# Causal mask on PE, values two steps behind exp, casts held back and a row list built on the chip, in an attention and mixture-of-experts layer on eight cores

## The chip, the cores and the metric

The kernel runs on one Trainium2 chip, as one program on all 8 cores. The cores don't talk to each other: each takes half of the rows of one of four sequences. The metric is device time in microseconds of the slowest core. Engines are named as in the profile: PE (matmuls), PEld (its weight loads), ACT (ScalarE), DVE (VectorE), POOL (GpSimd) and SP (SyncE, whose queue here only moves data). POOL's transfers go through one software queue (q0 in the profile), SP's through a hardware queue (q1).

## The reference, cut to what matters

```python
def _L0_attn_ref(x, w_kv_down, w_kv_up, w_q, w_out):   # x: [4, 4096, 1024], normalised
    kv = (x @ w_kv_down) @ w_kv_up                      # 1024 -> 128 -> 2048
    k, v = (kv[..., :HD], kv[..., HD:])                 # 16 heads of 64
    q = (x @ w_q).reshape(Bx, Tx, N_HEAD, HEAD_SIZE)
    att = jnp.einsum('bqhd,bkhd->bhqk', q, k) * scale
    att = jnp.where(causal, att, -jnp.inf)
    att = jax.nn.softmax(att, axis=-1)
    return jnp.einsum('bhqk,bkhd->bqhd', att, v).reshape(Bx, Tx, HD) @ w_out

def _L0_ffn_ref(...):                                   # x: rows, normalised again
    shared_out = jax.nn.silu(x @ shared_gate_w.T) * (x @ shared_up_w.T) @ shared_down_w.T
    routing_weights = jax.nn.softmax(x @ router_weight.T, axis=-1)
    _, top_idx = jax.lax.top_k(corrected, 6)            # 6 of 32 experts, weights normalised
    ...                                                 # each expert: silu(gate) * up, then down
    out = jnp.einsum('teh,te->th', y, combine) + shared_out

x = x + _L0_attn_ref(_layernorm(x), ...)
x = x + _L0_ffn_ref(_layernorm(x), ...)
```

## The kernel before

A core owns 2048 rows (every second tile of 128 of its sequence) and also reads the other 2048, for keys and values. Order is written out by hand on each engine, with counted semaphores between them; an engine does its list strictly in order. The stages are:

**First norm** (`att_*`, lines 206 to 396). Eight batches of four tiles of 128 rows. SP loads the tiles into `xstage` (eight buffers), DVE takes statistics, ACT scales into `p`, PE transposes into `pbt`, DVE evicts (L368), PE multiplies by `w_kv_down` and DVE evicts `latT`. DVE first writes constants into the key, query and value buffers (L348 to L355). POOL loads `w_q` after 8 normalised tiles.

**Casts** (`att_pool`). After the 20th normalised tile (`pa_xn`) POOL starts to copy all expert weights from f32 in HBM to bf16 in HBM: first `wsb` (the shared expert), then 64 transfers, two for each of 32 experts (`wgu`, `wdn`), at most four at a time. All stand on POOL's queue ahead of anything that POOL does later.

**Attention.** Eight passes of two heads, 72 steps each (576 in all). A step takes one or two key tiles against 512 queries. PE makes scores (L273) into one of two halves of `pbS`, ACT takes exp into one of four `p` buffers (L342), DVE multiplies the diagonal pieces by a 0/1 mask (L444), and PE multiplies by the values (L290) one step behind. The next pass's keys, queries and values are projected in between (L245 to L259) and evicted by DVE. The projections of the first pass come before the first step. When the last pass begins, SP loads 16 residual tiles of `x` into `xst` (L206), and after attention the shared weights `wsh` (L633).

**Output projection and second norm** (L698 on): four batches of four tiles; DVE adds the residual (L917) and takes statistics, ACT scales, PE transposes, DVE evicts.

**Shared expert, router and row list.** For four blocks of 512 rows PE does eight hidden blocks (gate L735, up L745; `shared_gu`), DVE multiplies (`shared_mul`, L944), and PE projects down (L760), DVE adds (L951). During the first block of rows DVE computes for each row and choice a position `posu` in a list ordered by expert, padded to blocks of 128. POOL then writes the row numbers into a list in HBM by 96 indirect transfers of 128 numbers (L1154), at most 12 under way; SP reads the list back (L643), PE transposes it (L784), and DVE turns it into `idsb`, which rules the gathers of rows. Weights of expert blocks are gathered into seven slots by POOL (L1161, L1168), once all casts are done.

**Routed blocks** (L794 to L850, 127 blocks) and the **combine** (L1139, L1218) end the kernel.

Of the kernel before, what the change touches and what calls it, by code (L numbers as in the profile page):

```python
# [20 lines left out]
I32 = mybir.dt.int32  # L21
# [35 lines left out]
IPP = 72  # L57


def _projection():  # L60
    tiles = [("k", c) for c in range(8)]
    for c in range(4):
        tiles += [("q", c), ("v", 2 * c), ("m", c), ("v", 2 * c + 1)]
    subs = []
    for n, (kind, c) in enumerate(tiles):
        parts = 4 if kind == "q" else 1
        for s in range(parts):
            subs.append((n, kind, c, s, s == parts - 1))
    return tiles, subs


def build_nc():
# [7 lines left out]
    d_idf = nc.dram_tensor("identf", [128, 128], F32, kind="ExternalInput").ap()  # L80
# [9 lines left out]
    d_fill = nc.dram_tensor("idfill", [NBLK, 128], F32, kind="ExternalInput").ap()  # L90
# [5 lines left out]
    d_ids = nc.dram_tensor("ids", [NBLK * 128, 1], F32, kind="Internal").ap()  # L96
# [21 lines left out]
    pbuf = [at(f"p{i}", 65536 + 2048 * i, 1024, BF16) for i in range(4)]  # L118
    absq = at("absq", 106496, 512, BF16)
# [23 lines left out]
    mcount, c = [], 0  # L143
    for it in ITS:
        c += 1 if MASKED[it[4]] else 0
        mcount.append(c)
# [3 lines left out]

    c_id = sem("c_id")
    c_msk = sem("c_mask")
# [6 lines left out]
    fill_done = sem("fill_done")  # L159
# [17 lines left out]
    d_msk = sem("d_msk")  # L177
# [31 lines left out]
    def att_pe():  # L209
# [28 lines left out]
        def project(p, k):  # L238
            n, kind, c, s, last = SUBS[k]
            out = pj[n % 2]  # L240
            seq = 24 * p + n
            if s == 0 and seq >= 2:
                TEN.wait_ge(pj_ev, seq - 1)
# [8 lines left out]
            elif kind == "m":  # L252
                TEN.wait_ge(k_mx, p + 1)
                TEN.wait_ge(pj_ev, seq - 1)
                ins = TEN.matmul(out[0:65, 0:512], kmx[:, 0:65], absq[:], start=True, stop=True)
# [8 lines left out]
        def scores(g):  # L264
            p, h, quarter, u, kind, j, first, last = ITS[g]
            if g % IPP == 0:
                TEN.wait_ge(pj_ev, 24 * (p + 1))
# [3 lines left out]
            for ks, dj, w, off in PIECES[kind]:  # L271
# [4 lines left out]
                                 start=True, stop=True)  # L276
            ins.then_inc(s_done, 1)

        def values(g):
            p, h, quarter, u, kind, j, first, last = ITS[g]  # L280
            if MASKED[kind]:
                TEN.wait_ge(d_msk, mcount[g])
            else:
                TEN.wait_ge(a_exp, g + 1)
# [3 lines left out]
            for m, (ks, dj, w, off) in enumerate(PIECES[kind]):  # L288
                col = (ks * 16 + j + dj) * 192 + h * 64
                ins = TEN.matmul(obank[u % 2][:, 512 - w:512], vb[p % 2][:, col:col + 128],  # L290
                                 pbuf[g % 4][:, off:off + w], start=(first and m == 0), stop=(last and m == n - 1))
# [5 lines left out]
        for k in range(NSUB):  # L297
            project(0, k)
        TEN.wait_ge(c_ones, 1)
        scores(0)  # L300
        scores(1)
        for g in range(NIT):
            if g + 2 < NIT:
                scores(g + 2)
            if g >= 1:
                values(g - 1)
# [3 lines left out]
        values(NIT - 1)  # L310
# [3 lines left out]
    def att_act():  # L314
# [14 lines left out]
        SCA.wait_ge(pa_tp, 32)  # L329
        for g in range(NIT):  # L330
            p, h, quarter, u, kind, j, first, last = ITS[g]
            SCA.wait_ge(s_done, g + 1)
            if g >= 4:
                SCA.wait_ge(v_av, g - 3)
            src = pbS[:, (g % 2) * 1024:(g % 2 + 1) * 1024]
            if kind == "diag1":
                SCA.activation(out=pbuf[g % 4][:].rearrange("p (s k) -> p s k", s=2)[:, :, 0:384],
                               in_=src.rearrange("p (s k) -> p s k", s=2)[:, :, 0:384],
                               func=AF.Exp).then_inc(a_exp, 1)
            else:  # L340
                w = 768 if kind == "diag2" else 1024
                SCA.activation(out=pbuf[g % 4][:, 0:w], in_=src[:, 0:w], func=AF.Exp).then_inc(a_exp, 1)  # L342

    def att_dve():
        VEC.memset(eps[:], 1e-5)
        VEC.memset(kmx[:], 0.0)
        for s in range(2):
            VEC.memset(kaug[s][1][0:64, :], 0.0)  # L348
            VEC.memset(qaug[s][1][0:64, :], 0.0)
            VEC.memset(kaug[s][0][64:65, :], 1.0)  # L350
            VEC.memset(vb[s][:].rearrange("p (t c) -> p t c", c=192)[:, :, 64:128], 1.0)
        VEC.drain()
        for s in range(2):
            VEC.memset(kaug[s][1][0:1, :], 1.0)
        VEC.drain().then_inc(c_ones, 1)  # L355
# [20 lines left out]
        for b in range(8):  # L376
# [9 lines left out]
            if b >= 2:  # L386
                evict_lat(b - 2)
# [7 lines left out]
            for it in range(4 * b, 4 * b + 4):  # L395
                evict_xT(it)
        evict_lat(6)
        evict_lat(7)

        def evict_projection(p, n):  # L400
# [5 lines left out]
            if kind == "k":  # L406
                VEC.tensor_copy(kaug[p % 2][0][lo, cols], src[lo, 0:512])
                VEC.tensor_copy(kaug[p % 2][1][hi, cols], src[hi, 0:512])
# [900 lines left out]
```

## Time and profile before

| | |
|---|---|
| median of 3 runs | 2492.82 us (2492.16 to 2547.69) |
| the profiled execution, device time | 2499.5 us |
| its span, core 7, the slowest | 2498.5 us |
| spans of the eight cores | 2452.0 to 2498.5 us |
| PE / DVE / ACT / POOL busy | 69% / 48% / 34% / 24% |
| chain that ended last | PE 49%, DMA 14%, DVE 14%, another core or an unknown queue 7%, issue 6%, ACT 4% |
| matmuls | 9373 |

The shares are means over stages with different limits. The page's 40 slices of 62.5 us show it: DMA is busy at nine tenths or more from the third slice to the eighteenth and moves 109 to 122 GB/s there for the most part, PE is idle in slices four and five, and the routed blocks are the long run of nines at the end of PE's row. Below, "span" is time from the first to the last instruction of a core; the device time is 1.0 us more.

### The profile page before, as it was taken

The page shows a single profiled execution, that of the slowest core. Times are in us where ns is not written, and L with a number is a line of the kernel's source. Part 1 is how long each engine was busy: PE and PEld are TensorE (multiplying, and loading weights), DVE is VectorE, ACT ScalarE, POOL GpSimd, SP SyncE. Part 2 cuts the span into 40 slices and gives each one's busy share as a digit, 9 for nine tenths or more (in the row PEclk, how much of TensorE's full clock was granted, in tenths as well). Part 3 has the DMA queues.
Part 4 walks back from the last instruction along what each step waited for, and adds up shares of the span by engine and source line. Part 5 has one row for each costly group of instructions (what it writes and reads, how often), then busy time and mean ns, then how long its engine had stood idle before and what let it go on. Part 6 is the DMA issues. An engine that isn't in the chain of part 4 may idle for free.

```text
span 2498.5 us, 33759 instructions; the slowest of 8 cores (2452.0 to 2498.5 us)
## 1 busy us (share of the span) xinstructions
PE 1727.6 (69%) x9373; PEld 832.0 (33%) x9373; DVE 1194.6 (48%) x2194; ACT 843.9 (34%) x928; POOL 602.9 (24%) x646
## 2 busy tenths in 40 slices
PE   1400269789789789956778528999999999994000
PEld 1200024334334334323433214555555554552000
DVE  6510376876876876525662102333333333332556
ACT  1300028668668668822200002222222222221000
POOL 0000000000000000000043424454454444454542
PEclk9655569889889889978889868999999999997555
DMA  5899999999999999994099516888888888746997
GB/s 134 181 119 120 113 111 122 109 109 112 109 109 110 110 109 109 119 131 148 35 93 74 58 36 210 286 287 287 280 277 298 288 287 280 235 140 202 323 333 276
DMA packets 108039, 428.95 MB, mean 172 GB/s; under 512 B 42193, under 2 KB 42832, under 8 KB 96032
## 3 DMA queue, kind: packets, MB, share of 16 engines
q0 software_dynamic: 71984, 295.48, 64.2%
q1 hardware_dynamic: 35888, 131.31, 19.2%
q8 instruction: 97, 1.59, 0.3%
q14 instruction: 70, 0.57, 0.1%
HBM read 749.61 MB, written 194.89 MB: 378 GB/s over the span
## 4 chain that ended last, share of the span: by engine, by line
PE 49%; DMA 14%; DVE 14%; another core or an unknown queue 7%; issue 6%; ACT 4%; DVEq 4%; POOL 2%; ACTq 0%; POOLq 0%; SPq 0%
PE pbB L835 9%; PE pbB L841 9%; PE pbS L814 9%; DMA ids<-tab,posu 7%; PE pbS L273 6%; PE pbB L290 5%; DMA cb<-ys,posu 5%; ACT p L342 3%; PE pbt L794 2%; PE pbt L249 2%; DVE ls L456 2%; PE pbS L698 2%; POOL cb L1218 2%; DVE cb L1139 1%
## 5 line engine op out<-in xcount | busy, mean ns | idle before, releaser
L342 ACT ACTIVATE p<-pbS 128x1024 bf16<-128x1024 f32 (+1 forms) x512 | 494.1, 995 | 237.4 <-PE pbS L273 229.2
L290 PE MATMUL pbB<-p,v 128*128 128x512 bf16 (+3 forms) x1280 | 353.5, 369 | 62.8 <-DVE p L444 62.7
L273 PE MATMUL pbS<-q,k 65*128 65x512 bf16 (+7 forms) x1280 | 355.8, 370 | 5.6 <-ACT p L342 2.8
L885 ACT ACTIVATE ysb<-pbS,wsc 128x1024 f32<-128x1024 f32 x127 | 141.4, 1113 | 430.9 <-PE pbS L814 377.4
L1117 DVE TENSOR_TENSOR hmb<-pbB,hss 128x512 bf16<-128x512 f32 x127 | 87.9, 692 | 400.5 <-PE pbB L841 311.4
L835 PE MATMUL pbB<-wbytes,xT 128*128 x1016 | 241.4, 380 | 6.8 <-DVE xT L1109 2.1
L814 PE MATMUL pbS<-wbytes,hTb 128*128 x1016 | 240.0, 379 | 1.0 <-DVE hTb L1133 1.0
L841 PE MATMUL pbB<-wbytes,xT 128*128 x1016 | 240.0, 379 | 0.0
L1168 POOL DMA_INDIRECT wbytes<-wdn,idxw x126 | 124.5, 988 | 305.4 <-DVE wsc L1128 276.7
L231 PE MATMUL pbt<-idn,p 128*128 128x128 bf16 x256 | 26.5, 274 | 244.7 <-ACT p L325 243.6
L290 PEld LDWEIGHTS pbB<-p,v 128*128 128x128 bf16 x1280 | 123.7, 101 | 211.2 <-issue 112.0
L506 POOL DMA_DIRECT2D wgu<-wallg x32 | 16.0, 501 | 636.4 <-DMA wgu<-wallg 636.4
L1139 DVE TENSOR_TENSOR cb<-cb 128x1024 f32<-128x1024 f32 x96 | 117.6, 1225 | 103.6 <-DMA cb<-ys,posu 63.3
L273 PEld LDWEIGHTS pbS<-q,k 65*128 65x128 bf16 (+1 forms) x1280 | 117.0, 102 | 149.9 <-issue 104.7
L1154 POOL DMA_INDIRECT ids<-tab,posu x96 | 95.1, 991 | 296.2 <-DVEq L1051 192.9
L893 ACT ACTIVATE hss<-pbB 128x512 bf16<-128x512 f32 x127 | 75.8, 597 | 203.4 <-PE pbB L835 184.3
L1161 POOL DMA_INDIRECT wbytes<-wgu,idxw x126 | 124.8, 990 | 74.0 <-DMA yout<-xst 37.4
L841 PEld LDWEIGHTS pbB<-wbytes,xT 128*128 128x128 bf16 x1016 | 99.5, 98 | 120.2 <-issue 0.6
L1175 POOL DMA_INDIRECT xl<-xn,idsb x127 | 122.2, 963 | 49.6 <-issue 41.8
L835 PEld LDWEIGHTS pbB<-wbytes,xT 128*128 128x128 bf16 x1016 | 98.1, 97 | 102.7 <-issue 16.2
L1109 DVE COPY xT<-pbt 128x1024 bf16<-128x1024 bf16 x127 | 87.8, 691 | 81.4 <-PE pbt L794 68.2
L814 PEld LDWEIGHTS pbS<-wbytes,hTb 128*128 128x128 bf16 x1016 | 94.3, 98 | 91.2 <-issue 1.2
(161 smaller groups left out, 2089.0 us busy)
## 6 DMA issues: line engine op xcount, KB each, us to landing
wgu<-wallg POOLq DMA_DIRECT2D x32, 2048.0 KB, 58.3
ys<-ysb SPq DMA_DIRECT2D x127, 512.0 KB
wdn<-walld POOLq DMA_DIRECT2D x32, 1024.0 KB, 58.0
xstage<-xown SPq DMA_DIRECT2D x16, 512.0 KB, 8.0
xstage<-xoth SPq DMA_DIRECT2D x16, 512.0 KB, 12.2
xst<-xown SPq DMA_DIRECT2D x16, 512.0 KB, 101.0
yout<-xst SPq DMA_DIRECT2D x16, 512.0 KB, 2.7
cb<-yout SPq DMA_DIRECT2D x16, 512.0 KB, 11.2
```

The source lines that it names most:

```text
L273: ins = TEN.matmul(pbS[:, (g % 2) * 1024 + off:(g % 2) * 1024 + off + w], kaug[p % 2][h][0:rows, col:col + 128], qaug[p % 2][h][0:rows, (q ...
L290: ins = TEN.matmul(obank[u % 2][:, 512 - w:512], vb[p % 2][:, col:col + 128], pbuf[g % 4][:, off:off + w], start=(first and m == 0), stop= ...
L342: SCA.activation(out=pbuf[g % 4][:, 0:w], in_=src[:, 0:w], func=AF.Exp).then_inc(a_exp, 1)
L814: ins = TEN.matmul(pbS[:, y0 + n * 512:y0 + (n + 1) * 512], hTb[:, (i % 2) * 512 + c * 128:(i % 2) * 512 + (c + 1) * 128], w_cols(i, 2 * ( ...
L835: ins = TEN.matmul(pbB[:, 0:512], xT[:, xt0 + cc * 128:xt0 + (cc + 1) * 128], w_cols(i, 2 * cc * 1024), start=(cc == 0), stop=(cc == 7))
L841: ins = TEN.matmul(pbB[:, 512:1024], xT[:, xt0 + cc * 128:xt0 + (cc + 1) * 128], w_cols(i, 2 * (cc * 1024 + 512)), start=(cc == 0), stop=( ...
L885: SCA.activation(out=ysb[:, (i % 2) * 1024:(i % 2 + 1) * 1024], in_=pbS[:, (i % 2) * 1024:(i % 2 + 1) * 1024], func=AF.Copy, scale=wsc[:, ...
L1139: ins = VEC.tensor_tensor(out=cb[:, b0:b0 + 1024], in0=cb[:, b0:b0 + 1024], in1=cb[:, b0 + (k + 1) * 1024:b0 + (k + 2) * 1024], op=ALU.add)
L1154: GPS.indirect_dma_start(out=d_ids[:, :], out_offset=bass.IndirectOffsetOnAxis(ap=posu[:, t * 6 + k:t * 6 + k + 1], axis=0), in_=tab[:, 18 ...
L1161: GPS.indirect_dma_start(out=wsl[:, s * WROW:s * WROW + 8192], out_offset=None, in_=d_wgu[:, :], in_offset=bass.IndirectOffsetOnAxis(ap=id ...
L1168: GPS.indirect_dma_start(out=wsl[:, s * WROW + 8192:(s + 1) * WROW], out_offset=None, in_=d_wdn[:, :], in_offset=bass.IndirectOffsetOnAxis ...
L1175: GPS.indirect_dma_start(out=xlf[:, b * ROWP // 2:(b * ROWP + ROW) // 2], out_offset=None, in_=d_xn[:, :], in_offset=bass.IndirectOffsetOn ...
```

## The change

It has these parts:

- the constants in the key, query and value buffers are written by POOL, not DVE;
- in the first norm DVE evicts a batch's transposes after the next batch's statistics;
- the casts start after the 26th normalised tile instead of the 20th;
- the first pass's projections are ordered anew and their evictions shared by ACT and DVE, the values by ACT alone, after the first two scores;
- the mask is added to the scores on PE: after each masked piece one more matmul of the identity with a mask of 0 and -30000; DVE's multiplications go;
- the values are taken two steps behind exp (`LAG = 2`), with five `p` buffers (`NP = 5`);
- the row list is made on the chip: DVE makes two one-hot tiles for each of the 96 groups of 128 numbers and PE sums their products in PSUM; the 96 transfers, the list in HBM and its transpose go;
- a gather of weights waits for the casts it needs instead of all, and SP's first load of weights for the two casts of expert 0.

```diff
+LAG = 2
+NP = 5
...
+                if MASKED[kind]:
+                    c0 = (g % 2) * 1024 + off
+                    ins = TEN.matmul(pbS[:, c0:c0 + 128], idn[:], msk[:, ks * 128:(ks + 1) * 128],
+                                     start=False, stop=True)
...
-            if MASKED[kind]:
-                TEN.wait_ge(d_msk, mcount[g])
-            else:
-                TEN.wait_ge(a_exp, g + 1)
+            TEN.wait_ge(a_exp, g + 1)
...
-        GPS.dma_start(out=d_ids.rearrange("(b p) o -> b (p o)", p=128), in_=d_fill[:, :]).then_inc(fill_done, 16)
-        GPS.wait_ge(pa_xn, 20)
+        GPS.wait_ge(pa_xn, 26)
...
+    def cast_wait(eng, e):
+        for q in range(4):
+            if 2 * e + 1 >= q:
+                eng.wait_ge(pre[q], 16 * ((2 * e + 1 - q) // 4 + 1))
+
+    def list_part(j):
+        return range(max(5 * (j - 12), 0), max(min(5 * (j - 11), 96), 0))
...
+        def list_mm(j):
+            for n in list_part(j):
+                TEN.wait_ge(r_oh, n + 1)
+                TEN.matmul(pbt[:, 0:256].bitcast(F32)[:, 0:NBLK], ohl[n % 4][:], ohb[n % 4][:, 0:NBLK],
+                           start=(n == 0), stop=(n == 95)).then_inc(r_acc, 1)
...
         for tb in range(4):
             for hc in range(8):
                 shared_gu(tb * 8 + hc)
+                list_mm(tb * 8 + hc)
...
+        def list_rows(j):
+            for n in list_part(j):
+                if n >= 4:
+                    VEC.wait_ge(r_acc, n - 3)
+                VEC.tensor_scalar(out=ohl[n % 4][:], in0=tab[:, 208:336], scalar1=lanf[:, n:n + 1],
+                                  scalar2=tab[:, 185 + n // 6:186 + n // 6], op0=ALU.is_equal, op1=ALU.mult)
+                VEC.tensor_scalar(out=ohb[n % 4][:], in0=tab[:, 208:336], scalar1=blkf[:, n:n + 1],
+                                  scalar2=None, op0=ALU.is_equal).then_inc(r_oh, 1)
...
         for tb in range(1, 4):
             for hc in range(8):
                 shared_mul(tb * 8 + hc)
+                list_rows(tb * 8 + hc)
...
-        GPS.wait_ge(r_pos, 1)
-        GPS.wait_ge(fill_done, 16)
-        for t in range(16):
-            for k in range(6):
-                n = t * 6 + k
-                if n >= 12:
-                    GPS.wait_ge(disp[n % 12], 16 * (n // 12))
-                GPS.indirect_dma_start(
-                    out=d_ids[:, :],
-                    out_offset=bass.IndirectOffsetOnAxis(ap=posu[:, t * 6 + k:t * 6 + k + 1], axis=0),
-                    in_=tab[:, 185 + t:186 + t], in_offset=None).then_inc(disp[n % 12], 16)
-
         def gu_gather(j):
             s = j % NSLOT
+            if j < 32:
+                cast_wait(GPS, j)
...
-        for q in range(4):
-            GPS.wait_ge(pre[q], 16 * 16)
         GPS.wait_ge(r_tab, 1)
```

Where instructions stand, first on POOL from the start of the program. Before, its loads and casts follow each other:

```order
L485 DMA wkvd_sb<-wkvd 128x8x128
L487 DMA wkvu_sb<-wkvu 128x2048
L488 DMA wrr<-wrT 128x8x32
L491 DMA wq_sb<-wq 128x8x1024
L493 DMA ids<-idfill 16x1016
L495 DMA wsb<-wshr 192x16384
L506 DMA wgu<-wallg 64x16384
L506 DMA wdn<-walld 32x16384
```

Now the constants stand between the third load and that of `w_q` (`k`, `q` and `v` are the key, query and value buffers):

```order
L517 DMA wrr<-wrT 128x8x32
L520 MEMSET k_46 64x4096
L521 MEMSET q_50 64x2048
L523 MEMSET k_45 1x4096
L525 MEMSET v_60 128x32x64
L520 MEMSET k_48 64x4096
L521 MEMSET q_52 64x2048
L523 MEMSET k_47 1x4096
L525 MEMSET v_61 128x32x64
L528 MEMSET k_46 1x4096
L528 MEMSET k_48 1x4096
L531 DMA wq_sb<-wq 128x8x1024
```

Ten memsets moved ahead of `w_q`, and so of every cast. On PE in the shared expert, second block of 512 rows, hidden blocks 12 and 13 (gate and up, eight matmuls each), there was before only

```order
L735 MATMUL pbS<-yT,wsh 128x512 x8
L745 MATMUL pbS<-yT,wsh 128x512 x8
L735 MATMUL pbS<-yT,wsh 128x512 x8
L745 MATMUL pbS<-yT,wsh 128x512 x8
```

and now (`ohl`, `ohb` are the one-hot tiles)

```order
L779 MATMUL pbS<-yT,wsh 128x512 x8
L789 MATMUL pbS<-yT,wsh 128x512 x8
L798 MATMUL pbt<-ohb_127,ohl_123 128x127
L798 MATMUL pbt<-ohb_128,ohl_124 128x127
L798 MATMUL pbt<-ohb_129,ohl_125 128x127
L798 MATMUL pbt<-ohb_130,ohl_126 128x127
L798 MATMUL pbt<-ohb_127,ohl_123 128x127
L779 MATMUL pbS<-yT,wsh 128x512 x8
L789 MATMUL pbS<-yT,wsh 128x512 x8
```

Five list matmuls now stand behind each of the last 20 hidden blocks, ahead of the next block's gate (in the last one there is one).

## Rows read from the trace of the kernel before

**Rows 1.** View of the cores: core, span, mean granted clock of TensorE.
```profile
core 5: 2471.2 us, clock 0.849
core 7: 2498.5 us, clock 0.847
```
**Rows 2.** Stretches: length, busy of PE, PEld, DVE, ACT, POOL, granted clock, DMA share, GB/s.
```profile
435.50:529.50 94.00, 80.97 (x398) 36.06 (x396) 69.73 (x127) 67.81 (x73) 3.48 (x7) 0.89 1.01 111
...
1000.70:1072.70 72.00, 67.85 (x318) 26.97 (x317) 34.94 (x67) 65.70 (x71) 2.49 (x5) 0.95 0.99 118
...
1123.00:1210.00 87.00, 56.18 (x433) 32.17 (x434) 48.86 (x86) 21.01 (x21) 0.00 (x0) 0.81 0.39 135
1210.00:1494.00 284.00, 187.71 (x801) 80.57 (x799) 92.15 (x188) 21.02 (x34) 97.17 (x98) 0.83 0.61 56
1508.00:2281.00 773.00, 758.09 (x4564) 391.63 (x4564) 271.53 (x635) 217.21 (x254) 361.33 (x369) 1.00 0.78 259
```
**Rows 3.** POOL in order of time: start, length, instruction, idle before and its releaser.
```profile
106.38 0.55 POOL L495 DMA_DIRECT2D wsb<-wshr  x1 [44.09 <-ACT p L325]
```
**Rows 4.** The tile `wdn`: its casts, first and last start, and time to landing.
```profile
L506 POOL DMA_DIRECT2D wdn<-walld x32: 497/497/522, 107.4 to 1065.9; - x32
...
DMA to landing us min/median/max: 56.6/58.0/123.5
```
**Rows 5.** DVE in order of time, last batch of the first norm.
```profile
279.69 1.29 DVE L380 BATCH_NORM_STATS2 ast<-xstage 128x6 f32<-128x512 f32 x2 [33.39 <-DMA xstage<-xoth]
```
**Rows 6.** DVE in order of time, residual additions after attention.
```profile
1113.06 1.23 DVE L917 TENSOR_TENSOR xst<-pbS,xst 128x1024 f32<-128x1024 f32 x1 [27.53 <-DMA xst<-xown]
```
**Rows 7.** Stretches, columns as in rows 2: first loads, and the end of the casts.
```profile
10.00:20.00 10.00, 0.00 (x0) 0.00 (x0) 8.36 (x4) 0.00 (x0) 0.00 (x0) 1.00 1.05 257
1120.00:1140.00 20.00, 10.68 (x44) 4.21 (x42) 10.42 (x18) 4.93 (x5) 0.00 (x0) 0.83 1.01 334
```
**Rows 8.** Line 917: least, median and most ns, first and last start.
```profile
L917 DVE TENSOR_TENSOR xst<-pbS,xst x16: 1171/1225/1226, 1083.2 to 1191.3; 128x1024 f32<-128x1024 f32 x16
```
**Rows 9.** First norm in order of time: last memset, two batches, transposes.
```profile
32.53 3.47 DVE L354 MEMSET k<- 1x4096 bf16 x1 [0.80 <-issue]
...
49.23 4.84 DVE L380 BATCH_NORM_STATS2 ast<-xstage 128x6 f32<-128x512 f32 x8
...
61.85 1.06 PE L231 MATMUL pbt<-idn,p 128*128 128x128 bf16 x16
...
94.50 4.83 DVE L380 BATCH_NORM_STATS2 ast<-xstage 128x6 f32<-128x512 f32 x8
```
**Rows 10.** Who waited for whom, 400 to 1000 us: total us, times, longest.
```profile
PE pbB L290 <- DVE p L444: 52.8, 40, 3.3
```
**Rows 11.** PE in order of time, shared expert to the first routed block.
```profile
1209.82 1.89 PE L735 MATMUL pbS<-yT,wsh 128*128 128x512 bf16 x8
1211.54 1.89 PE L745 MATMUL pbS<-yT,wsh 128*128 128x512 bf16 x8
...
1284.41 3.57 PE L745 MATMUL pbS<-yT,wsh 128*128 128x512 bf16 x8 [4.03 <-DVE smidn L944]
...
1477.59 0.45 PE L784 MATMUL pbt<-idfn,idl 127*128 127x127 f32 x1 [49.62 <-DMA idfn<-identf]
1477.83 15.60 PE L760 MATMUL pbB<-wsh,smidn 128*128 128x512 bf16 x64
...
1508.42 3.56 PE L835 MATMUL pbB<-wbytes,xT 128*128 x8 [1.05 <-DVE xT L1109]
```
**Rows 12.** Groups by line and form, 1200 to 1500 us: busy, mean ns, idle before.
```profile
L944 DVE TENSOR_TENSOR smidn<-pbS,hss 128x512 bf16<-128x512 f32 x32 | 22.0, 692 | 85.1 <-PE pbS L745 73.8 <-remote 4.6 <-issue 3.4
...
L1082 DVE SCALAR_TENSOR_TENSOR slotf<-rel3f,tab 128x127 f32<-128x127 f32 x4 | 0.9, 282 | 0.0
...
L1076 DVE TENSOR_SCALAR idxf<-ebf,tab 128x127 f32<-128x127 f32 x1 | 0.3, 278 | 0.0
```
**Rows 13.** Line 835 on core 5: first and last start.
```profile
L835 PE MATMUL pbB<-wbytes,xT x1016: 376/379/634, 1469.9 to 2236.9; 128*128 x170
```

More of the change, by code:

```diff
@@ L57 @@
 IPP = 72
+LAG = 2
+NP = 5
 def _projection():
     tiles = [("k", c) for c in range(8)]
-    for c in range(4):
-        tiles += [("q", c), ("v", 2 * c), ("m", c), ("v", 2 * c + 1)]
+    tiles += [("q", 0), ("q", 1), ("m", 0), ("q", 2), ("m", 1), ("q", 3), ("m", 2), ("m", 3)]
+    tiles += [("v", c) for c in range(8)]
     subs = []
@@ L290, in values @@
                 ins = TEN.matmul(obank[u % 2][:, 512 - w:512], vb[p % 2][:, col:col + 128],
-                                 pbuf[g % 4][:, off:off + w], start=(first and m == 0), stop=(last and m == n - 1))
+                                 pbuf[g % NP][:, off:off + w], start=(first and m == 0), stop=(last and m == n - 1))
             ins.then_inc(v_av, 1)
@@ L304, in att_pe @@
                 scores(g + 2)
-            if g >= 1:
-                values(g - 1)
+            if g >= LAG:
+                values(g - LAG)
             if g // IPP < 7:
@@ L309, in att_pe @@
                     project(g // IPP + 1, k)
-        values(NIT - 1)
+        for g in range(NIT - LAG, NIT):
+            values(g)
         TEN.wait_ge(w_out, 16)
@@ L394, in att_dve @@
             VEC.drain().then_inc(pa_rstd, 1)
[L395 to L398, printed above, removed]
+            if b >= 1:
+                for it in range(4 * b - 4, 4 * b):
+                    evict_xT(it)
+        for it in range(28, 32):
+            evict_xT(it)
+        for b in range(5, 8):
+            evict_lat(b)
         def evict_projection(p, n):
@@ L489, in att_pool @@
                       in_=d_wrT.rearrange("(g p) n -> p g n", p=128)).then_inc(wr_in, 16)
+        for s in range(2):
+            GPS.memset(kaug[s][1][0:64, :], 0.0)
+            GPS.memset(qaug[s][1][0:64, :], 0.0)
+            GPS.drain()
+            GPS.memset(kaug[s][0][64:65, :], 1.0)
+            GPS.drain()
+            GPS.memset(vb[s][:].rearrange("p (t c) -> p t c", c=192)[:, :, 64:128], 1.0)
+        GPS.drain()
+        for s in range(2):
+            GPS.memset(kaug[s][1][0:1, :], 1.0)
+        GPS.drain().then_inc(c_ones, 1)
         GPS.wait_ge(pa_xn, 8)
@@ L594, in build_nc @@
     x1_out = [sem(f"x1_out{g}") for g in range(3)]
-    disp = [sem(f"disp{q}") for q in range(12)]
+    r_oh = sem("r_oh")
+    r_acc = sem("r_acc")
     slot_in = sem("slot_in")
@@ L1181, in slot_gather @@
             dn_gather(j)
-        for q in range(4):
-            GPS.wait_ge(pre[q], 16 * 16)
         GPS.wait_ge(r_tab, 1)
```

171 lines of the change are left out of this document (94 added, 77 removed).

## The prediction

> **What bounds the kernel now.** I read the view of the cores, then busy time in stretches, then the chain of waits, and last the order of time on each engine around each long idle time. The span is 2498.5 us on core 7 [rows 1]; the device time of that execution is 2499.5, and the median of the runs is 2492.8, 6.7 lower, which I take off at the end.
>
> In stretches [rows 2] the core does: first norm and projections up to 344 us, attention to about 1080, output projection and second norm to 1210, shared expert with router and row list to 1494, 127 blocks of the routed experts from 1508 to 2281, and the combine. The blocks need 773 us at a granted clock of 1.00 with PE busy 758 us of them; nothing there changes but a few waits on POOL.
>
> The reader should look at the DMA column. Through attention (second pass and last pass in the rows) it is full at 111 to 118 GB/s: these are the casts of the weights, 65 transfers on POOL's queue. The first is issued at 106.4 [rows 3]; the last at 1065.9, and one takes 58.0 us to land [rows 4], so they end at about 1124. While they run, the queue of SP barely moves. In the first norm DVE waits for four tiles of 512 KB one after the other, 33.4 us for the last, and works 1.3 us on each [rows 5]: one tile per 35 us, 15 GB/s. After attention the residual tiles meet the same: DVE gets two, then idles 27.5 us for the third [rows 6]. In the slice that begins when the casts end 334 GB/s move [rows 7], and only then do most of the 16 tiles flow; the last is added at 1191.3 [rows 8].
>
> So two things set the time between 106 and 1210: **the end of the casts**, and what must be done after it. Attention in between ends only some 40 us before the casts do.
>
> **The change part by part.**
>
> *First norm, memsets and projections.* The memsets leave DVE (the last begins at 32.5), x is read at once, and evictions come one batch later. Batches now start 15 us apart (the rows at 49.2 and 94.5 are three batches apart) [rows 9]. With the evictions under ACT's work I take 6.6 us of statistics and reciprocals plus 4 us of evictions, 10.7 us, and a start at some 14 us for the first scale; that puts the 26th normalised tile at 81 us. The tiles up to there and w_q are 20 MB: 78 us at 257 GB/s, the best slice of the start [rows 7]. At today's pace of 15 us a batch it would be 107. I take 88 us for the first cast, against 106.4, nearer to the first bounds. POOL's memsets (32,768 elements a partition) cost 28 us at DVE's 3.47 us for 4096 [rows 9]; they are hidden up to 88 us, that is up to three times that price, and beyond it they delay the casts one for one. The four starved tiles are nearly all in before the casts begin, so exp starts near 150 instead of 344.
>
> *Masks on PE, values two steps behind, five buffers.* A pass of 72 steps takes 94 us, the last one without projections 72, and ACT has 66 to 68 us of exp in each [rows 2]. PE waits 52.8 us in 6.4 passes for masks [rows 10], about 8 a pass; 64 mask matmuls a pass at 66 ns (16 transposes of the same size take 1.06 us [rows 9]) add 4. I take 83 us a pass, bounds 74 and 96. Attention then ends near 810, and the residual loads, released one pass before the end, start near 731.
>
> All of this is **worth nothing by itself**: its cover is the casts, which hide up to 300 us of it. It moves two things alone.
>
> *(a) The end of the casts.* Their length is 1124 - 106.4 = 1017.6 us. SP's tiles now run beside them for 380 us instead of some 290. With a tile moving at 15 GB/s the total is 118 instead of 111 GB/s [rows 2], so the casts may lose 8 of 111 at worst, 7 us in those 90; I add 3 us, between that and nothing. End: 88 + 1018 + 3 = 1109 instead of 1124, a gain of 15. Bounds: first cast at 80 to 110, so a gain of 23 to a loss of 7.
>
> *(b) What is left after it.* From 731 to 1109 at 35 us a tile 10.7 residual tiles land, against 3.5 before (released near 1000, at the start of the last pass). Now the four batches of output projection, add, norm and transposes all stand behind the casts: 1210 - 1124 = 86 us. Two of them will be done, and the third partly. A batch takes about 20 us, so 45 us remain: a gain of 41. With an attention pass of 96 us only eight tiles are in (gain about 30); with 74 us twelve (gain 55).
>
> *(c) Row list on the chip.* The shared stage takes 284 us, from 1209.8 to about 1493.4 [rows 11]. Its gate or up projection is eight matmuls in 1.73 us, the starts of two such groups apart. Without the 96 scatters and the wait of 49.6 us for the list, what is left is the piece up to 1284.4 (75 us, with DVE's tables), the slow group there (3), 22 hidden blocks of 3.45 us (76) and three times four tiles of down projection of 3.45 us (41): 195 us. The list puts five pairs of DVE instructions and five matmuls behind each of the last 20 hidden blocks. PE must wait for them, since DVE does shared_mul first, and shared_mul needs PE's last matmul: 0.2 us to start, 0.6 for the multiply (692 ns, overlapped [rows 12]), then five pairs. A DVE instruction of 128x127 f32 takes 278 ns and four of that size stand 0.23 us apart (0.9 us for all) [rows 12], so a pair is 0.45 and five 2.25; the last matmul, priced by the f32 transpose of 0.45 us [rows 11], adds 0.5. That is **3.6 us a block, 72 us in all**. Bounds: 2.3 us a block if the pairs overlap fully (46), 7 us if the gaps also drop the clock, so that both groups take 3.4 us instead of 1.7, as the one at 1284.4 did after 4 us of idling [rows 11] (140). I take 72: 195 + 72 = 267, a gain of 17. What queues behind those waits is the next hidden block and through it ACT and the store of x1.
>
> POOL's slot gathers stand behind the last cast and behind the stores of x1, as before; the 15 us from there to the first block [rows 11] stay. The four more waits ahead of each gather cost POOL well under its idle share. Blocks and combine stay.
>
> **Sum.** 15 + 41 + 17 = 73 us. Core 7 would end at 2425.5. But before, the cores entered the blocks between 1470 and 1514 and core 5 took 2471.2 - 1469.9 = 1001 us from there [rows 1, 13], core 7 only 990. The scatters, which spread them, are gone, so the slowest may be core 5's kind: about 5 us more, 2431 with the launch. Less 6.7: **2424 us**.
>
> **One rule beside it.** The trace first: with casts running a tile of SP takes 35 us [rows 5], 15 GB/s beside 105. The Trainium skill, DMA: Bandwidth & Descriptors, section "Queues, rings and completion order", says that a DMA engine takes turns between its queues packet by packet. By that rule the trace agrees if a cast's packet is much the larger; if turns meant equal shares, a tile would take under 10 us, which is rival 1.
>
> **The rivals.**
> 1. *SP's tiles are not starved.* With half of 111 GB/s a tile takes 9.5 us and all 16 are in by 884; the two shared weights that the stage needs first (4.2 MB) follow by 960, the stage is over by 1227, behind the last cast, and the first block starts near 1242, 195 us before my forecast: about 2230. Against it: the four tiles of the first norm, and the third residual tile, took about 35 us each beside the casts [rows 5, 6]. Chance 0.04.
> 2. *The list is cheap and the tail short*: 2.3 us a block and one batch after the casts: 26 + 15 us less, 2383. Chance 0.12.
> 3. *The list is dear*: PE's gaps drop the clock and a block costs 7 us: 68 more, 2492, no change. For it: the stage's clock is already low at 0.83 [rows 2]. Against: the gap that cost a group its clock was 4 us, and the gaps here are about 1.5. Chance 0.14.
> 4. *The change moves nothing*: the casts start no earlier and the residual tiles come no faster, since the work after them is bound by one chain: 2493. Chance 0.05.
> 5. *Slower*: POOL's memsets hold back w_q and the casts. Everything behind them moves one for one. The casts would have to start 73 us later than I say (161) to eat the gain and at 210 for a loss of 2%, with memsets of 6 ns an element, seven times DVE's 0.85; at 215 the time is 2551. Nothing in the trace prices a POOL memset of this size, but a factor of seven is far. Chance 0.05.
>
> **How the numbers follow.** The forecast has 0.60, the rivals 0.04, 0.12, 0.14, 0.05 and 0.05. Its own spread is 8 us each way for the cast start, 12 for the tail, 20 for the list, 6 for the slowest core: 25 together. The range 2375 to 2470 holds it and rival 2, and reaches towards rival 3. Two per cent, about what a measurement of this kernel can tell from no change, is 50 us: faster means below 2443. That takes 0.58 of the forecast's 0.60 less a small tail (0.56), and rivals 1 and 2: 0.72. Within 2%: rivals 3 and 4 and the tail, 0.23. Slower 0.05.
>
> **What would show it.** Right: first cast near 88, exp from about 150, attention over near 810, then PE idle for 300 us on residual tiles; DMA rate jumping near 1109; shared expert from about 1155 over 267 us; in its last 20 hidden blocks 3.6 us more each; first block near 1437. Wrong: residual tiles closer together than 35 us beside casts, a cast start after 110, a shared stage over 300 us or under 240, or a block stage that is no longer 773 us.

## The result, and the profile after

| | before | changed |
|---|---|---|
| median | 2510.1 us (4 runs beside the changed kernel) | 2464.8 us (4 runs) |
| undisturbed runs | 2492.2 and 2492.8 us | 2427.5, 2432.6 and 2432.9 us |
| ratio, 95% interval | | 0.9753 [0.9724, 0.9782] |

Two of the four executions of each kernel fell in a slower state of the chip, which the ratio leaves out, so the undisturbed times are those to set beside a forecast. For the changed kernel they are two of the four and a fifth of 2427.5 us, 2431.0 on average; the profile shown is of the one of 2432.9. The forecast was 2424 us, a ratio of 0.972 to 2492.8.

View of the cores of the changed kernel (core, span, mean granted clock); core 1 is read from here on, and core 7 is shown since it was the slowest in [rows 1]:

```profile
core 1: 2431.7 us, clock 0.871
core 7: 2403.6 us, clock 0.871
```

POOL in order of time (start, length, instruction, idle before and its releaser), then the casts of `wdn`, as in [rows 3, 4]:

```profile
4.14 3.57 POOL L520 MEMSET k<- 64x4096 bf16 x1
...
49.75 6.95 POOL L528 MEMSET k<- 1x4096 bf16 x2
57.37 0.89 POOL L531 DMA_DIRECT2D wq_sb<-wq  x1 [0.66 <-issue]
86.48 0.58 POOL L534 DMA_DIRECT2D wsb<-wshr  x1 [28.22 <-ACT p L343]
```
```profile
L545 POOL DMA_DIRECT2D wdn<-walld x32: 497/497/622, 87.6 to 1031.6; - x32
...
DMA to landing us min/median/max: 56.3/57.7/111.8
```

The memsets cost POOL 3.5 us for 4096 elements, what they cost DVE, and end at 56.7. Then POOL idles 28 us for the 26th tile, so they hold nothing back. The casts run from 86.5 to 1031.6 + 57.7 = 1089.3.

Stretches of core 1, with the columns of [rows 2]: one attention pass, the last pass, attention's end to the casts' end, the tail behind them, the shared stage, the blocks:

```profile
507.20:602.00 94.80, 83.00 (x464) 41.44 (x463) 62.29 (x95) 67.96 (x73) 2.99 (x6) 0.91 1.00 111
789.40:858.60 69.20, 68.19 (x380) 29.93 (x379) 27.33 (x36) 65.53 (x72) 2.49 (x5) 1.00 1.00 121
859.00:1089.00 230.00, 48.86 (x226) 21.24 (x224) 31.10 (x53) 11.53 (x12) 5.97 (x12) 0.62 0.99 121
...
1089.00:1145.00 56.00, 36.65 (x288) 21.32 (x288) 28.94 (x49) 11.15 (x11) 0.00 (x0) 0.74 0.49 165
1145.00:1416.00 271.00, 225.59 (x1000) 107.19 (x1000) 135.70 (x384) 21.02 (x34) 2.08 (x2) 0.94 0.15 58
1431.30:2200.00 768.70, 752.26 (x4533) 388.98 (x4534) 269.39 (x630) 214.08 (x251) 360.78 (x369) 1.00 0.80 258
```

Attention ends at 859 instead of 1073, and then PE does 49 us of work in 230. DVE in order of time and line 964 (the residual addition, L917 before) say why, and answer to [rows 6, 8]:

```profile
L964 DVE TENSOR_TENSOR xst<-pbS,xst x16: 1171/1224/1226, 868.8 to 1127.1; 128x1024 f32<-128x1024 f32 x16
...
1000.11 1.23 DVE L964 TENSOR_TENSOR xst<-pbS,xst 128x1024 f32<-128x1024 f32 x1 [33.51 <-DMA xst<-xown]
1031.35 1.22 DVE L964 TENSOR_TENSOR xst<-pbS,xst 128x1024 f32<-128x1024 f32 x1 [30.01 <-DMA xst<-xown]
1065.63 1.23 DVE L964 TENSOR_TENSOR xst<-pbS,xst 128x1024 f32<-128x1024 f32 x1 [33.06 <-DMA xst<-xown]
1090.29 1.23 DVE L964 TENSOR_TENSOR xst<-pbS,xst 128x1024 f32<-128x1024 f32 x1 [13.54 <-DMA xst<-xown]
```

From 859 DVE waits 195.9 us for eight of these tiles; beside the casts they come 30 to 35 us apart. The queues of the same stretch (860 to 1060 us; packets, MB, time share) show how SP is starved:

```profile
q0 software_dynamic: 862, 20.94, 92.1%
q1 hardware_dynamic: 863, 3.14, 7.8%
```

Both queues send one packet in turn, 862 against 863. In shorter stretches of 40 and 60 us on cores 1, 3 and 5 the two counts never differ by more than 4. A packet of the casts' queue holds 20.94 MB / 862 = 24.3 KB on average, one of SP's 3.6 KB, so SP gets 13% of the bytes: 15.7 GB/s. The Trainium skill, DMA: Bandwidth & Descriptors, section "Queues, rings and completion order", says that a DMA engine takes turns by whole packets; the trace agrees.

Waits of core 1 between 230 and 785 us (total us, times, longest), where [rows 10] had PE waiting for the mask:

```profile
DVE os L483 <- PE pbB L303: 105.0, 30, 9.2
...
PE pbt L251 <- DVE kmxp L448: 52.3, 27, 3.4
...
PE pbt L265 <- DVE q L471: 11.1, 6, 1.9
PE pbt L255 <- DVE kmxp L448: 8.8, 6, 1.8
```

Last the list, DVE and PE in order of time in one of the last 20 hidden blocks, and PE at the first routed block [rows 11]:

```profile
1305.17 0.69 DVE L991 TENSOR_TENSOR smidn<-pbS,hss 128x512 bf16<-128x512 f32 x1 [4.17 <-PE pbS L789]
1305.77 0.34 DVE L1111 TENSOR_SCALAR ohl<-tab,lanf 128x128 f32<-128x128 f32 x1
1306.03 0.28 DVE L1113 TENSOR_SCALAR ohb<-tab,blkf 128x128 f32<-128x128 f32 x1
...
1306.45 2.26 PE L798 MATMUL pbt<-ohb,ohl 128*128 128x127 f32 x10 [1.39 <-DVE ohb L1113]
...
1308.55 2.98 PE L779 MATMUL pbS<-yT,wsh 128*128 128x512 bf16 x7
...
1431.26 3.57 PE L882 MATMUL pbB<-wbytes,xT 128*128 x8 [1.05 <-issue]
```

### The profile page after: what moved, and what is told of

The parts are those of the page before. It is cut to its first block, busy times and chain, and to the rows that moved or that the text cites. A ratio compares the mean times of both kernels' runs of the same rounds, so it can differ in the third digit from the quotient of the medians.

```text
span 2431.7 us, 35085 instructions; the slowest of 8 cores (2403.6 to 2431.7 us)
## 1 busy us (share of the span) xinstructions
PE 1775.6 (73%) x10076; PEld 896.6 (37%) x10076; DVE 1135.8 (47%) x2104; ACT 854.8 (35%) x948; POOL 535.1 (22%) x559
## 4 chain that ended last, share of the span: by engine, by line
PE 61%; DVE 13%; another core or an unknown queue 8%; DMA 8%; issue 4%; DVEq 4%; POOL 2%; ACT 1%; SPq 0%; POOLq 0%; ACTq 0%
PE pbB L882 9%; PE pbS L861 9%; PE pbB L888 9%; PE pbS L281 8%; PE pbB L303 8%; DMA cb<-ys,posu 6%; PE pbt L841 2%; PE pbS L779 2%; PE pbS L789 2%; PE pbt L255 2%; PE pbt L798 2%; PE pbB L810 2%; PE pbS L742 2%; POOL cb L1270 1%
## 5 line engine op out<-in xcount | busy, mean ns | idle before, releaser
L281 PE MATMUL pbS<-q,k 65*128 65x512 bf16 (+7 forms) x1280 | 365.8, 361 | 5.7 <-ACT p L384 2.3
L303 PE MATMUL pbB<-p,v 128*128 128x512 bf16 (+3 forms) x1280 | 345.3, 361 | 0.0
L742 PE MATMUL pbS<-wout_sb,yT 128*128 128x512 bf16 x256 | 69.3, 437 | 118.2 <-DVE xst L964 118.2
L1270 POOL DMA_INDIRECT cb<-ys,posu x96 | 98.4, 1025 | 102.6 <-DVE cb L1203 55.9
## 6 DMA issues: line engine op xcount, KB each, us to landing
wdn<-walld POOLq DMA_DIRECT2D x32, 1024.0 KB, 57.7
```

The source lines that it names most:

```text
L281: ins = TEN.matmul(pbS[:, (g % 2) * 1024 + off:(g % 2) * 1024 + off + w], kaug[p % 2][h][0:rows, col:col + 128], qaug[p % 2][h][0:rows, (q ...
L742: ins = TEN.matmul(pbS[:, (t % 2) * 1024 + n * 512:(t % 2) * 1024 + (n + 1) * 512], yT[:, p * 2048 + t * 128:p * 2048 + (t + 1) * 128], wo ...
L1270: GPS.indirect_dma_start(out=cb[:, c0:c0 + 1024], out_offset=None, in_=d_ys[:, :], in_offset=bass.IndirectOffsetOnAxis(ap=posu[:, t * 6 + ...
```

## The experiments

The twelve runs went in three sets, each on one chip with the kernel before beside it. The kernel before itself spread further there than in the first measurement (2509 to 2546 us in the first set, 2493 to 2525 in the second, 2507 to 2537 in the third, against 2492 to 2493 above), so ratios are compared where there is one. The changed kernel ran in the first set alone; a comparison with it from another set goes across two chips. Where milestones are given, they are of the profiled execution.

**The changed kernel again**, as the base. Nothing is edited.

> The changed kernel as it is, timed beside its variants. Both theories: about 0.975 of the kernel before, near 2430 us; exp starts 140, attention pass 92 us, casts 88 to 1092, shared expert 1147 to 1417, first routed block near 1433.

Ratio 0.9669 [0.9589, 0.9749], its shortest run 2437.1 us; core 1 has its first cast at 87, casts' end at 1100, shared stage 1151 to 1422, first block 1437. Casts took 1014 us here and 1003 above.

**Casts at the 20th tile again.**

```diff
-        GPS.wait_ge(pa_xn, 26)
+        GPS.wait_ge(pa_xn, 20)
```

> The changed kernel with the casts released after the 20th normalised tile again. Theory 1 (the casts and what is left behind them set the time): casts start some 15 us earlier, near 72, and end near 1077; four x tiles are starved (4 x 35 us), so exp starts near 270 and the last pass near 920, only 4 residual tiles are in when the casts end, and the shared expert starts about 85 us behind their end, near 1162: 10 to 20 us slower than the changed kernel, 2440 to 2450. Theory 2 (what is saved in the first norm counts in full): the starved tiles cost their 130 us, about 2560.

Ratio 0.9763 [0.9702, 0.9824]; the shortest run is 2465.6 against 2437.1, 28 us, where I expected 10 to 20. The casts start some 22 us earlier (the first of `wdn` at 65 to 68 us against 86 to 90) and end some 10 us earlier, at 1087 to 1100 against 1098 to 1108. DVE on core 3 waits again for tiles of the first norm (total us, times, longest):

```profile
DVE ast L413 <- DMA xstage<-xoth: 125.2, 4, 34.1
DVE ast L413 <- DMA xstage<-xown: 50.1, 2, 43.5
```

Six tiles are caught, where four were before the change; exp starts at 264 to 328 and the residual loads 120 us and more later, so fewer are in: the shared stage starts 76 to 90 us behind the casts instead of 50 to 56. The loss is all in that tail, less the 10 us by which the casts end earlier.

**Only the cast start, on the kernel before.**

```diff
-        GPS.wait_ge(pa_xn, 20)
+        GPS.wait_ge(pa_xn, 26)
```

> The kernel before with one number changed: the casts start after 26 normalised tiles instead of 20. Theory: the stall of DVE by four tiles at 35 us each goes (two tiles are still out when casts start), so exp starts near 200 instead of 344, attention ends near 950, and more residual tiles are in by the end of the casts; the first cast moves from 106 to about 128, the casts end about 22 us later, near 1140, and the tail behind them falls from 86 to about 50 us. Sum: 22 later, 36 shorter: 10 to 15 us faster than before. Rival (attention's early end is worth nothing, only the cast start counts): 20 us slower. Second rival (the 145 us of the stall come off the time): 2360 or below.

Ratio 0.9976 [0.9931, 1.0022]: no change. A stall of DVE of 137 us is gone (exp from 208 instead of 344) and buys nothing. POOL, casts and residual additions on core 3:

```profile
133.75 0.55 POOL L495 DMA_DIRECT2D wsb<-wshr  x1 [71.87 <-ACT p L325]
```
```profile
L917 DVE TENSOR_TENSOR xst<-pbS,xst x16: 1171/1225/1226, 943.7 to 1189.1; 128x1024 f32<-128x1024 f32 x16
```

The casts start 27 us later, the tail is 15 us shorter or so, and the last addition stands at 1189.1 where [rows 8] have 1191.3. I had put the cast start at 128 and the tail at 50 us; they are 134 and some 70.

**The attention part undone**: masks back on DVE, values one step behind, four buffers.

```diff
-LAG = 2
-NP = 5
+LAG = 1
+NP = 4
...
-                    ins = TEN.matmul(pbS[:, c0:c0 + 128], idn[:], msk[:, ks * 128:(ks + 1) * 128],
-                                     start=False, stop=True)
...
+            if MASKED[kind]:
+                TEN.wait_ge(d_msk, mcount[g])
+            else:
+                TEN.wait_ge(a_exp, g + 1)
```

> The changed kernel with the attention loop of before: mask on DVE, values one step behind, four p buffers. Theory 1: no difference beyond 5 us in the whole, since attention ends 230 us before the casts do; a pass takes 94 us or a little more against 92 and the last pass 72 against 69. Theory 2 (attention is worth what it saves): 13 us slower from the passes alone, 2446. Theory 3 (masks cost DVE time that the projections need now): passes near 100 us, and still no difference in the whole beyond 10 us, since fewer than two residual tiles less are in.

Ratio 0.9676 [0.9626, 0.9727] against 0.9669: worth nothing. Passes are 92.6 us and the last 71 to 72, against 91 to 95 and 69. Waits of its core 3 between 230 and 785 us:

```profile
PE pbB L308 <- DVE p L491: 57.1, 46, 3.3
...
PE pbt L257 <- DVE kmxp L453: 11.6, 6, 2.5
```

With masks on DVE, PE waits 57 us for them and 12 for the key evictions; with masks on PE it waits 61 for the key evictions. One wait stands for the other.

**The key maximum left out**, to price DVE's evictions. In passes 2 to 8 the reduction behind a key eviction is not issued, so later passes use the first one's maximum.

```diff
-                    VEC.tensor_copy(kaug[p % 2][1][hi, cols], src[hi, 0:512])
+                    VEC.tensor_copy(kaug[p % 2][1][hi, cols], src[hi, 0:512]).then_inc(pj_ev, 1)
...
-                VEC.reduce_max(kmxp[:, c:c + 1], src[:, 0:512], axis=AX.X,
-                               apply_absolute_value=True).then_inc(pj_ev, 1)
```

> The changed kernel without DVE's reduce_max behind the key evictions of passes 2 to 8 (the key maximum of the first pass stays in use): 8 of some 36 evictions a pass, about 5.5 us of DVE's work in each. This leaves a part of the computation out. Theory (the pass stays at 92 us since PE waits for DVE's evictions of the projections, 66 us in seven passes for kmxp, in the place of the wait for masks): these waits fall to under 20 us in all and a pass to about 86. Rival (PE's own work is what fills the pass: busy 82 to 86 of 92 us at a granted clock of 0.90 to 0.95): a pass stays above 90 and the idle time only changes its name. In both the total stays within 5 us, since attention ends 200 us ahead of the casts.

One execution, core 5. A pass falls to about 89.4 us, by 3 and not 6, and the wait does not go:

```profile
PE pbt L251 <- DVE k L445: 35.4, 24, 2.7
```

I read what is left as the round trip through two PSUM buffers: PE, two evictions of 0.69 us, PE; no run with a third buffer tested it. The total is 2437.5, as the changed kernel.

**Mask matmuls twice**, to price one on PE.

```diff
+                    TEN.matmul(pbS[:, c0:c0 + 128], idn[:], msk[:, ks * 128:(ks + 1) * 128],
+                               start=False, stop=False)
                     ins = TEN.matmul(pbS[:, c0:c0 + 128], idn[:], msk[:, ks * 128:(ks + 1) * 128],
```

> The changed kernel with each mask matmul issued twice (64 more of 128x128 a pass; the mask is only more negative). It measures what one costs PE. Theory (PE's work fills the pass, and a mask matmul costs more than the 66 ns that the prediction took, for it has a weight load of its own and accumulates where the matmul ahead of it has just written): the last pass, 69.1 us with PE busy 69.0, grows by 4 us at 66 ns and by up to 14 at its record's 219 ns; I expect 5 to 8, and about as much in a pass with projections. Rival (PE has slack between scores, ACT's exp sets the pass): under 2 us a pass.

One execution, core 5. The last pass grows from 69.1 to 71.7 us, one with projections from about 92.5 to 95.4: 2.6 / 64 = 41 ns and 2.9 / 64 = 45 ns each. The record of such a matmul says 219 ns, so its length isn't its price; my 66 ns was too much as well. Both prices rest on one execution on another chip, and the changed kernel's passes with projections differ by some 2 us among themselves (91 to 95), so the last pass is the better one. So neither the masks nor DVE's reduction alone explains the 9 us between 83 and 92; each is worth about 3 us a pass.

**The list undone**: 96 transfers on POOL's queue, read back and transposed.

```diff
-                list_mm(tb * 8 + hc)
...
-                list_rows(tb * 8 + hc)
...
+        for t in range(16):
+            for k in range(6):
...
+                GPS.indirect_dma_start(
+                    out=d_ids[:, :],
```

> The changed kernel with the row list made as before: 96 indirect transfers on POOL's queue, read back and transposed. Attention, memsets and the cast start stay changed. Theory (the list on the chip is worth the 17 us that the prediction gave it): the shared stage takes 284 us here instead of 270, the cores reach the first block at more different times (some 40 us between the first and the last, against about 20), and the time is 15 to 25 us above the changed kernel's. Rival (what the 20 hidden blocks pay for the list is as much as what the scatters and their wait cost): the same time within 5 us. Second rival (the scatters no longer hurt, since they now start behind a cast queue that ends earlier): shared stage 255 to 265, time 5 to 10 us below.

Ratio 0.9694 [0.9631, 0.9758] against 0.9669: no difference that can be told. In the profiled execution, which took 2476 us where the shortest took 2427, the shared stage takes 254 to 282 us, by core, and 257 to 278 on cores 4 to 7, which end by 2419; with the list on the chip it takes 270 to 271 on every core.

**First norm, memsets and cast start alone**: attention and list undone together.

```diff
-LAG = 2
-NP = 5
+LAG = 1
+NP = 4
...
-                list_mm(tb * 8 + hc)
...
-                list_rows(tb * 8 + hc)
```

> The changed kernel with both the attention part (masks back on DVE, values one step behind exp, four p buffers) and the row list (96 transfers again) undone: what is left of the change is the first norm, the memsets on POOL, the first pass's projections and the cast start. Theory (the whole gain is the earlier end of the casts and the residual tiles that land before it; the other two parts bring nothing to the slowest core): casts from about 90 to 1095, shared stage from 1150, within 8 us of the changed kernel, ratio to the kernel before 0.965 to 0.975. Rival (the two parts each cover for the other, and the gain needs one of them): ratio above 0.98. Second rival (the list costs more than the transfers did, on most cores): ratio under 0.963.

Ratio 0.9772 [0.9693, 0.9851], a little over the 0.965 to 0.975 that I expected; shortest run 2450.2 us. Casts end at 1098 to 1113 and the shared stage starts at 1151 to 1161, as in the changed kernel; it then takes 250 to 291 us. On core 6, the slowest (first row), PE waits 84.2 us for the list; the second row is its stage.

```profile
PE pbt L853 <- DMA idfn<-identf: 84.2, 1, 84.2
```
```profile
1160.00:1452.00 292.00, 179.45 (x793) 78.98 (x809) 92.35 (x188) 21.05 (x34) 95.85 (x98) 0.82 0.65 54
```

So by the middle values this part carries 2.3%, where the changed kernel as a whole has 3.3% on one chip and 2.5% on another: most of the gain, but the interval of 0.8% each way leaves the share open. Which of the norm's order, the memsets and the projections brings it no run split; the cast start alone brings nothing to the kernel before. The list undone costs 0.3% in one pair of runs and 1.0% in the other, both across two chips and within the intervals, so its share stays open too.

**The list ahead of the multiply**, four pairs a block on the last 24 hidden blocks.

```diff
-        return range(max(5 * (j - 12), 0), max(min(5 * (j - 11), 96), 0))
+        return range(4 * (j - 8), 4 * (j - 7)) if j >= 8 else range(0)
...
-                shared_mul(tb * 8 + hc)
                 list_rows(tb * 8 + hc)
+                shared_mul(tb * 8 + hc)
```

> The changed kernel with the row list in 24 parts of four instead of 20 of five, from hidden block 8 on, and DVE writing a part's one-hot tiles ahead of the multiply, while PE is still in the hidden block. Theory 1 (PE waits for DVE behind each hidden block, 1.4 us, and then at DVE's pace): the waits go, and only PE's own 0.4 us for each of 96 list matmuls stays, 38 us instead of 73: the shared stage takes 236 us instead of 271 and the whole is 30 to 35 us shorter, near 2398. Theory 2 (the list's cost is PE's f32 matmuls): the stage stays within 5 us of 271.

Ratio 0.9464 [0.9403, 0.9524]: some 50 us less than the changed kernel on the same chip (2386 to 2395 against 2437 to 2448 us), the stage 219.5 us on each core. Core 1, PE in order of time:

```profile
1249.77 1.05 PE L798 MATMUL pbt<-ohb,ohl 128*128 128x127 f32 x8
1250.66 1.89 PE L779 MATMUL pbS<-yT,wsh 128*128 128x512 bf16 x8
1252.39 1.89 PE L789 MATMUL pbS<-yT,wsh 128*128 128x512 bf16 x8
1254.11 1.05 PE L798 MATMUL pbt<-ohb,ohl 128*128 128x127 f32 x8
```

A block is 4.34 us, 0.89 for four list matmuls without a wait. I had priced them at 0.4 us each; back to back they take 0.22, hence 219 and not 236.

**Four pairs a block, still behind the multiply**, which splits that edit.

```diff
-        return range(max(5 * (j - 12), 0), max(min(5 * (j - 11), 96), 0))
+        return range(4 * (j - 8), 4 * (j - 7)) if j >= 8 else range(0)
```

> The changed kernel with the list's pairs spread as four on each of the last 24 hidden blocks instead of five on the last 20, but still behind shared_mul on DVE. It splits the edit of the run with the list ahead (stage 219.5 us against 270.5) in two. Theory (the order on DVE is what counts: PE waits for shared_mul and then for each pair at DVE's pace): a block costs 3.1 us more than its 3.45 instead of 3.65 more, 24 times is 74 us against 73, so the stage stays at 268 to 274. Rival (four pairs fit in the four buffers, so DVE never waits for PE and the spreading itself brings most of the 50 us): stage under 240.

Ratio 0.9755 [0.9692, 0.9817], stage 277 us. Its core 1, as above:

```profile
1300.15 1.81 PE L798 MATMUL pbt<-ohb,ohl 128*128 128x127 f32 x8 [1.40 <-DVE ohb L1113]
```

The spreading brings nothing (it pays the first wait of 1.4 us 24 times instead of 20); the order on DVE brings all of it. The pairs need nothing of PE's block, yet stood behind the one instruction that does.

**Residual tiles and shared weights among the casts**, on POOL's queue instead of SP's.

```diff
+            if n == 46:
+                GPS.wait_ge(pj_done, 24 * 8)
+                GPS.wait_ge(s_done, IPP * 7)
+                for t in range(16):
+                    GPS.dma_start(out=xst[:, t * 1024:(t + 1) * 1024],
+                                  in_=d_xown[t * 128:(t + 1) * 128, :]).then_inc(xres[t], 16)
+            if n == 50:
...
+                for j in range(2):
+                    GPS.dma_start(out=wsh[:, j * 8192:(j + 1) * 8192],
+                                  in_=d_wsb[:, j * 8192:(j + 1) * 8192]).then_inc(wsh_in[j], 16)
```

> The changed kernel with the 16 residual tiles and the three shared weights loaded by POOL's queue, issued among the casts (from the 47th, 51st and 55th on) instead of by SP beside them. Nothing else moves. Theory (SP's tile gets 15 GB/s because the two queues take turns by packet, and the whole stretch from attention's end to the first block hangs on those tiles): a 512 KB tile takes some 5 us, the 16 tiles are in about 80 us after the first is issued, the output projection is over within some 110 us of attention's end, the shared stage starts at 950 to 1020 instead of 1147 and runs beside the casts; casts end 20 to 45 us later; the first block starts behind the shared stage or the last cast, whichever is later, at 1240 to 1300 instead of 1431, and the time is 140 to 190 us shorter. Rival (the tiles are slow because the casts fill all 16 engines whatever queue they come from): tiles still 25 to 35 us apart, no gain, casts longer by the tiles' bytes.

2251.1 and 2260.3 us, the shortest of four runs, some 185 less than the changed kernel took on another chip, and 10% less than the kernel before took beside them. Core 1: issue and landing of the 16 tiles, and the residual additions (columns as in [rows 8]):

```profile
L540 POOL DMA_DIRECT2D xst<-xown x16: 535/535/542, 789.8 to 797.6; - x16
...
DMA to landing us min/median/max: 35.0/43.1/52.7
```
```profile
L967 DVE TENSOR_TENSOR xst<-pbS,xst x16: 1171/1225/1225, 869.8 to 946.8; 128x1024 f32<-128x1024 f32 x16
```

All 16 land within 53 us of issue, DVE waits for none, and the additions end at 946.8 instead of 1127.1. The shared stage starts at 957 to 973 beside the casts, whose last starts at 1071.7, 20 to 42 us later, by core, than in the changed kernel. It is not the size of the tiles' own packets that slows them: on POOL's queue 2345 of the 2461 packets between 790 and 850 us are still under 8 KB. This shows what bounds the changed kernel between 859 and 1145: the turns of the two queues, and no work. The shared weights were moved in the same edit, so what each move is worth for the total was not split; DVE's waits between 859 and 1089 are for the tiles alone.

**Both edits together**: the tiles among the casts and the list ahead of the multiply.

```diff
+            if n == 46:
...
+        return range(4 * (j - 8), 4 * (j - 7)) if j >= 8 else range(0)
...
                 list_rows(tb * 8 + hc)
+                shared_mul(tb * 8 + hc)
```

> Residual tiles and shared weights among the casts, and the list's DVE work ahead of the multiply, four pairs a hidden block from the ninth on (the two edits of which each was or is run alone). Theory: the two gains add only where the shared stage, not the last cast, sets the first block. Shared stage 220 us from about 980 to 1200; the last cast ends at about 1130; first block near 1215, 48 us before the kernel with the tiles alone, and 190 to 240 us less than the changed kernel. Rival (beside casts the stage loses what the list edit gave, since the matmuls wait for weights or stores of x1 that crawl): the same time as the kernel with the tiles alone.

Ratio 0.8812 [0.8741, 0.8883], 2212.6 to 2217.4 us: 12% less than the kernel before and the best version here. Core 2, the slowest, from attention's end on:

```profile
860.00:970.00 110.00, 75.66 (x510) 41.41 (x515) 60.02 (x102) 23.15 (x23) 5.14 (x10) 0.83 0.99 137
970.00:1205.00 235.00, 212.75 (x981) 107.20 (x1000) 136.00 (x383) 21.06 (x34) 5.59 (x9) 0.87 0.82 141
1228.00:2000.00 772.00, 750.55 (x4480) 389.34 (x4564) 269.18 (x635) 217.57 (x254) 360.33 (x367) 0.99 0.78 256
```

Here the stages follow each other with PE busy nine tenths of the shared stage. Its length is 222 to 234 us, by core, beside the casts.

## Why the prediction came out as it did

The forecast of 2424 is 7 us below the 2431.0 that the undisturbed executions took on average, and before its last correction it was 2431. It is that close in part by luck, because misses of both signs cancelled:

| step | predicted | measured (core 1) |
|---|---|---|
| first cast | 88 | 86.5 |
| exp starts | 150 | 141 |
| attention pass | 83 | 91 to 95, last 69 |
| attention ends | 810 | 859 |
| residual tile beside casts | 35 us | 30 to 35 us |
| casts end | 1109 | 1089 |
| tail behind the casts | 45 us | 56 us |
| shared stage | 267 us | 271 us |
| first block | 1437 | 1431 |
| slowest core from there | 1001 us | 1000 us |
| off for the median | 6.7 us | 1.9 us (2432.9 to 2431.0) |

- **Bound by the casts and what stands behind them**: right. The stretch from 859 to 1089 with PE idle for most of it is there, and the tiles moved among the casts (185 us less) show that it is the starved queue.
- **The attention part is worth nothing by itself**: right, by undoing it (0.9676 against 0.9669).
- **The step "I take 83 us a pass" failed.** Its own rows give 94 - 8 + 4 = 90; the other 7 us came off without a row. The pass took about 92.5. It also let the mask wait vanish; in its place PE waits 61 us for the key evictions in six passes, about 10 a pass, since projections and DVE's evictions share two PSUM buffers. With the masks back on DVE that wait is 12 us, so the masks had covered it. The masks on PE cost about 3 us a pass (41 to 45 ns each, not 66), the reduction about 3; what the rest is made of no run split.
- **The tail of 45 us failed with it**, and the text had the case: with a pass of 96 us, eight tiles in and a gain of about 30 instead of 41. The pass is 92.5, eight tiles are in, the ninth lands at the very end of the casts, and the gain is 86 - 56 = 30 us.
- **The length of the casts, 1018 + 3, was too long** by 18 us here (1003) and by 7 on the other chip (1014). The two differ by more than the 3 us that I reasoned about.
- **The list at 3.6 us a block**: right in size (the blocks pay 1.4 us of wait and 2.26 of matmuls at DVE's pace) and 267 against 271. Its credit of 17 us was taken against core 7's stage of 284, and is weaker than it looked: undone, the stage is 254 to 282 us by core in one run and 250 to 291 in another, and the ratio moves by 0.3% and 1.0%, neither clear of noise. The list levels the cores rather than shortens the stage.
- **Rival 3, a dearer list**, is there in part: 2.98 us for seven matmuls of the group at 1308.55 is 0.43 each, twice the 0.22 of a group at full speed, behind the gap in that block. It is in four of the 20 blocks, all of which have the gap, and the stage's mean clock is 0.94.
- **Rival 5, the memsets**: 28.3 us in all, done by 56.7, with 28 us of slack.
- **The first block stands where it should, and so the sum.** 64 us of the 77 between 1508 and 1431 come from the end of the casts and the tail, the rest from the stage; the slowest core gives 10 back (1000 against 990). The forecast's own milestones, a first block at 1437 and 1001 us from there, add up to 2438; its sum took only 5 of the 11 us between core 5 and core 7, without a row for the choice.

## What to carry to other kernels

Where a hardware queue carries small packets beside a software queue with large ones, the small one gets its share of turns, not of bytes. Put what is needed soon into the large queue in its place; here that was worth two to three times all the parts of the change together. When a wait on an engine is taken away, ask which round trip it covered, and put work that depends on nothing ahead of the instruction that waits: the same DVE work in another order took 50 us off the stage.

## What the runs showed of the hardware

- Two DMA queues took turns packet for packet, 862 to 863 in 200 us, at 24.3 and 3.6 KB a packet on average.
- Tiles issued in a row on the casts' own queue raised the core's rate to 175 GB/s between 770 and 859 us, where casts alone move 111; 16 landed within 53 us of issue.
- A POOL memset of 4096 elements takes 3.5 us with 1 partition and with 64 alike, as on DVE.
- A 128-column matmul into a group just written cost PE some 41 to 45 ns (one execution), with a record of 219 ns; an f32 matmul of 128x127 took 0.22 us back to back.
